# The tail of a GNN and LSTM kernel: pairs split among TensorE, GpSimd and VectorE, and the last step in halves

### Which function is being tuned?

```python
def _lstm_last(Wih, Whh, bih, bhh, xs):       # xs [windows, p, H]
    def step(carry, x_t):
        h, c = carry
        g = x_t @ Wih.T + h @ Whh.T + bias
        i, f, gg, o = jnp.split(g, 4, axis=-1)
        c = sigmoid(f) * c + sigmoid(i) * tanh(gg)
        h = sigmoid(o) * tanh(c)
        return ((h, c), None)
...
h = relu(einsum('ts,bsh->bth', adj, x @ Wg0 + bg0))
h = relu(einsum('ts,bsh->bth', adj, h @ Wg1 + bg1))
for p in range(1, 5):
    last = _lstm_last(Wih[p-1], Whh[p-1], ..., windows of p nodes of h)
    h = h.at[:, arange(nw) * p + (p - 1), :].set(last)
...
x = x + _L0_gnn_ref(relu(layernorm(x)), adj, W, a)
x = x + _L1_gnn_ref(relu(layernorm(x)), adj, ...)
```

### What was edited?

`SUMMED`, the pairs that TensorE adds in PSUM, goes from 8, 9 and 15 to 10 alone. Pairs 8 and 9 become `POOLED`: TensorE turns them, ScalarE copies them from PSUM to free rows of `lw`, and GpSimd adds x. The joins of the last round's third step go from VectorE to GpSimd. In the last step of group 1 the sigmoid of F, two cell operations, the tanh and `result_h` run in two halves of 256 columns; the first half of the result covers pairs 12 and 13, the second pairs 14 and 15. SyncE stores pair 11 ahead of pair 10, and `HALVED` is put in ascending order.

```diff
@@ -273,14 +278,21 @@
         WITHIN = PAIRS // 2
-        SUMMED = [8, 9, 15]
-        HALVED = [12, 13, 15, 14]
+        POOLED = [8, 9]
+        SUMMED = [10]
+        HALVED = [12, 13, 14, 15]
         def added(q):
             if q in SUMMED:
                 return e_out, SUMMED.index(q) + 1
-            return d_out, q + 1 - sum(e < q for e in SUMMED)
+            if q in POOLED:
+                return p_out, POOLED.index(q) + 1
+            return d_out, q + 1 - sum(e < q for e in SUMMED + POOLED)
+
+        def turned(q):
+
+            return q + 1 - sum(e < q for e in SUMMED)
         def bank_out(q):
@@ -320,6 +332,8 @@
         def acts_before(r, k):
             return act_base[r] + (0 if k == 0 else GATES + 5 * (k - 1))
+
+        HALVES = [slice(0, 256), slice(256, 512)]
         def window_cols(buf, r, par, k):
@@ -344,6 +358,15 @@
         result_of = [result[:, i, :] for result in (result0, result1) for i in range(2)]
+
+        def to_result(r, par, k, ins_of, c=slice(0, 4)):
+
+            to = result_of[chunk_of(r, par) // 8].rearrange("f (c b t) -> f c b t", c=4, b=2)
+            for q in range(3):
+                run = slice(2 * RUN[q], 2 * (RUN[q] + RUNS[q]))
+                ins = ins_of(to[:, c, :, 4 * q + k:N:12],
+                             lambda v: v[:, c, run].rearrange("f c (a b) -> f c b a", b=2))
+            return ins
         def wl(part, p, m):
@@ -371,7 +394,7 @@
                 sp.wait_ge(*added(q))
                 sp.dma_start(out_v[:, q * 4 + lo:q * 4 + hi, :], xs[:, q * 4 + lo:q * 4 + hi, :]).then_inc(stored, 16)
-            for q in range(PAIRS - len(HALVED)):
+            for q in list(range(WITHIN)) + [8, 9, 11, 10]:
                 store(q, 0, 4)
             for q in HALVED:
@@ -510,6 +533,16 @@
                         split_weights(*piece)
             nc.gpsimd.nop().then_inc(wl_ok, 1)
+            for par in range(2):
+                pool.wait_ge(c_lo[par], part_base[END] + LAST - 1)
+                hi, lo = (window_cols(h, END, par, LAST - 2).bitcast(fp32) for h in (h_hi, h_lo))
+                to_result(END, par, LAST - 2, lambda to, part: nc.gpsimd.tensor_tensor(to, part(hi), part(lo), ALU.add)
+                          ).then_inc(p_join, 1)
+            for n_, q in enumerate(POOLED):
+                pool.wait_ge(p_in, n_ + 1)
+                xq = xs[:, q * 4:q * 4 + 4, :].rearrange("p k f -> p (k f)")
+                nc.gpsimd.tensor_tensor(xq, lw[:, 0, n_, :], xq, ALU.add).then_inc(p_out, 1)
+
         @block.scalar
         def _(act):
             act.dma_start(wt[:, :], w_gat_t).then_inc(gat_w_in, 16)
@@ -644,6 +677,13 @@
                                      ACT.Tanh if g == G else ACT.Sigmoid,
                                      bias=bl[:, (p - 1) * GATES + g:(p - 1) * GATES + g + 1]
                                      ).then_inc(c_act[par], 1)
+
+            def forget_halves():
+                act.wait_ge(c_gate[1], gate_base[END] + 3 + 4 * (LAST - 2) + 3)
+                for h in HALVES:
+                    nc.scalar.activation(lw[:, 1, F, h], ps[:, 4 + F, h], ACT.Sigmoid,
+                                         bias=bl[:, (LAST - 1) * GATES + F:(LAST - 1) * GATES + F + 1]
+                                         ).then_inc(c_act[1], 1)
             for r in range(len(ROUNDS)):
                 p = steps_of(r)
@@ -660,11 +700,20 @@
                 for k in range(1, p):
                     for par in range(2):
                         for g in (I, G, F, O):
-                            gate(r, k, par, g)
+                            if (r, k, par, g) == (END, LAST - 1, 1, F):
+                                forget_halves()
+                            else:
+                                gate(r, k, par, g)
                         if (k, par) != (p - 1, 1):
                             cell_tanh(r, k, par)
-            cell_tanh(len(ROUNDS) - 1, LAST - 1, 1)
-
+            for n_, h in enumerate(HALVES):
+                act.wait_ge(last_cell, n_ + 1)
+                nc.scalar.activation(lw[:, 1, R_TC, h], lw[:, 1, R_C, h], ACT.Tanh).then_inc(c_act[1], 1)
+
+            for n_, q in enumerate(POOLED):
+
+                act.wait_ge(d_T, turned(q))
+                nc.scalar.activation(lw[:, 0, n_, :], ps[:, bank_out(q), :], ACT.Copy).then_inc(p_in, 1)
             for n_, q in enumerate(SUMMED):
                 act.wait_ge(e_sum, n_ + 1)
                 nc.scalar.activation(xs[:, q * 4:q * 4 + 4, :].rearrange("p k f -> p (k f)"), ps[:, bank_out(q), :],
@@ -881,15 +930,6 @@
                 nc.vector.tensor_tensor(lo, shaped(lw[:, par, R_H, :]), hi.bitcast(fp32), ALU.subtract
                                         ).then_inc(c_lo[par], 1)
-            def to_result(r, par, k, ins_of):
-
-                to = result_of[chunk_of(r, par) // 8].rearrange("f (c b t) -> f c b t", c=4, b=2)
-                for q in range(3):
-                    run = slice(2 * RUN[q], 2 * (RUN[q] + RUNS[q]))
-                    ins = ins_of(to[:, :, :, 4 * q + k:N:12],
-                                 lambda v: v[:, :, run].rearrange("f c (a b) -> f c b a", b=2))
-                return ins
-
             def result_h(r, par):
                 acts(r, LAST - 1, par, 5)
                 o, tc = (like_window(lw[:, par, n_, :], r, par) for n_ in (O, R_TC))
@@ -918,8 +958,28 @@
                 dve.wait_ge(c_fc[par], fc_base[r] + k)
                 nc.vector.tensor_tensor(c, c, ig, ALU.add).then_inc(c_cell[par], 1)
+            def last_cell_halves():
+
+                c, ig, f = (lw[:, 1, n_, :] for n_ in (R_C, R_IG, F))
+                acts(END, LAST - 1, 1, 2)
+                nc.vector.tensor_tensor(ig, lw[:, 1, I, :], lw[:, 1, G, :], ALU.mult).then_inc(c_ig[1], 1)
+                for n_, h in enumerate(HALVES):
+                    acts(END, LAST - 1, 1, 3 + n_)
+                    nc.vector.tensor_tensor(c[:, h], f[:, h], c[:, h], ALU.mult).then_inc(last_fc, 1)
+                    if n_ == 0:
+                        dve.wait_ge(c_ig[1], fc_base[END] + LAST - 1)
+                    dve.wait_ge(last_fc, n_ + 1)
+                    nc.vector.tensor_tensor(c[:, h], c[:, h], ig[:, h], ALU.add).then_inc(last_cell, 1)
+
+            def last_result_halves():
+                for n_ in range(2):
+                    acts(END, LAST - 1, 1, 6 + n_)
+                    o, tc = (like_window(lw[:, 1, v, :], END, 1) for v in (O, R_TC))
+                    to_result(END, 1, LAST - 1, lambda to, part: nc.vector.tensor_tensor(to, part(o), part(tc), ALU.mult),
+                              slice(2 * n_, 2 * n_ + 2)).then_inc(c_h[1], 1)
+
             def add_pair(q):
-                dve.wait_ge(d_T, added(q)[1])
+                dve.wait_ge(d_T, turned(q))
                 xq = xs[:, q * 4:q * 4 + 4, :].rearrange("p k f -> p (k f)")
                 nc.vector.tensor_tensor(xq, ps[:, bank_out(q), :], xq, ALU.add).then_inc(d_out, 1)
@@ -946,8 +1006,11 @@
                     for par in range(2):
                         if (k, par) == (0, 0):
                             continue
-                        cell(r, k, par)
-                        if p == LAST and k > 0:
+                        if (r, k, par) == (END, LAST - 1, 1):
+                            last_cell_halves()
+                        else:
+                            cell(r, k, par)
+                        if p == LAST and k > 0 and (r, k) != (END, LAST - 1):
                             join(r, k - 1, par)
                         if r == END and (k, par) == (0, 1):
                             add_pair(1)
@@ -962,9 +1025,9 @@
                         if r == END and (k, par) == (0, 1):
                             add_pair(2)
-            result_h(END, 1)
+            last_result_halves()
             for q in range(WITHIN, PAIRS):
-                if q not in SUMMED:
+                if q not in SUMMED + POOLED:
                     add_pair(q)
         @block.tensor
@@ -1213,22 +1276,21 @@
                 ins.then_inc(e_sum, 1)
-            pe.wait_ge(c_act[0], a_total - 1)
-            residual(8)
             pe.wait_ge(c_h[0], h_total)
-            sum_pair(8)
-            residual(9)
-            sum_pair(9)
-            transpose_pair(10)
+            pe.wait_ge(p_join, 1)
+            transpose_pair(8)
+            transpose_pair(9)
+            residual(10)
+            sum_pair(10)
             pe.wait_ge(d_out, WITHIN)
             transpose_pair(11)
-            pe.wait_ge(c_act[1], a_total - 1)
-            residual(15)
+            pe.wait_ge(p_join, 2)
             pe.wait_ge(c_h[1], h_total)
             transpose_pair(12)
-            sum_pair(15)
             transpose_pair(13)
+            pe.wait_ge(c_h[1], h_total + 1)
             transpose_pair(14)
+            transpose_pair(15)
 # ---- launch: one core; inputs laid out for the program, types as they come ----
```

(5 more changed lines are left out.)

### What does the profiler show before the change?

The page is one execution under the profiler, slowest core; times in us unless marked ns, Lnnn a source line. Parts: engine busy times, 40 slices in busy tenths (PEclk is TensorE's granted clock), DMA queues, the critical chain, the costliest instruction groups (busy, mean ns, idle before and its releaser), DMA issues.

```text
span 442.9 us, 7799 instructions
## 1 busy us (share of the span) xinstructions
PE 422.6 (95%) x2472; PEld 368.1 (83%) x2472; DVE 375.8 (85%) x994; ACT 312.5 (71%) x587; POOL 110.7 (25%) x209
## 2 busy tenths in 40 slices
PE   7679999979999999999999999999999999999995
PEld 6467888869888888888788888999999988887884
DVE  5999999998688888887678888878878789888995
ACT  3779999964777777777767766867767765575552
POOL 4578532313779676630000000000000000000000
PEclk9999999999999999999999999999999999999999
DMA  8920000000000000000000000000000000002116
GB/s 243 332 70 1 1 3 0 0 0 1 2 0 1 1 0 0 0 0 2 0 1 1 0 1 0 1 2 0 1 1 0 2 1 0 1 24 72 48 47 191
DMA packets 14213, 11.68 MB, mean 26 GB/s; under 512 B 1123, under 2 KB 12390, under 8 KB 13926
## 3 DMA queue, kind: packets, MB, share of 16 engines
q1 hardware_dynamic: 12118, 10.11, 7.6%
q10 hardware_dynamic: 2064, 1.18, 1.0%
HBM read 7.10 MB, written 4.19 MB: 25 GB/s over the span
## 4 chain that ended last, share of the span: by engine, by line
PE 78%; DVE 15%; issue 2%; ACT 2%; DMA 1%; DVEq 1%; ACTq 0%
PE ps L1052 48%; PE ps L1196 12%; PE ps L1200 6%; DVE score L768 4%; DVE score L734 3%; PE ps L1032 3%; DVE stats L683 2%; PE ps L1098 2%; DVE xs L782 1%; PE ps L1007 1%; PE ps L1044 1%; ACT work L643 1%; DVE stats L724 1%; PE ps L1143 1%; PE ps L1122 1%
## 5 line engine op out<-in xcount | busy, mean ns | idle before, releaser
L643 ACT ACTIVATE work<-ps,bl 128x512 f32<-128x512 f32 (+2 forms) x204 | 111.1, 628 | 26.7 <-PE ps L1200 19.3
L1052 PE MATMUL ps<-h_hi,wl_hi 128*128 128x512 f32 (+3 forms) x252 | 93.5, 371 | 0.9 <-DVE xs L924 0.8
L1052 PE MATMUL ps<-h_hi,wl_lo 128*128 128x512 f32 (+3 forms) x252 | 92.8, 368 | 0.0
L1052 PE MATMUL ps<-h_lo,wl_hi 128*128 128x512 f32 (+3 forms) x252 | 92.7, 368 | 0.0
L633 ACT ACTIVATE work<-work 128x512 f32<-128x512 f32 (+2 forms) x56 | 31.5, 571 | 45.4 <-DVE work L919 34.6
L496 POOL TENSOR_SCALAR v_norm<-xs,scale,shift 128x128 f32<-128x128 f32 x64 | 44.0, 701 | 42.8 <-DVE s_lo L844 36.4
L1052 PEld LDWEIGHTS ps<-h_hi,wl_hi 128*128 128x128 f32 x252 | 47.5, 188 | 8.3 <-issue 1.2
L1052 PEld LDWEIGHTS ps<-h_lo,wl_hi 128*128 128x128 f32 x252 | 47.4, 188 | 6.6
L1052 PEld LDWEIGHTS ps<-h_hi,wl_lo 128*128 128x128 f32 x252 | 47.5, 188 | 5.6
L1196 PE MATMUL ps<-s_hi,wl_hi 128*128 128x512 f32 (+2 forms) x144 | 51.7, 362 | 0.0
L1196 PE MATMUL ps<-s_hi,wl_lo 128*128 128x512 f32 (+2 forms) x144 | 51.2, 358 | 0.0
(11 more groups left out here) (137 smaller groups left out, 940.1 us busy)
## 6 DMA issues: line engine op xcount, KB each, us to landing
result<-xs SPq DMA_DIRECT2D x12, 256.0 KB, 2.3
work<-in_w_ih_t SPq DMA_DIRECT2D x1, 1024.0 KB, 10.5
work<-in_w_hh_t SPq DMA_DIRECT2D x1, 1024.0 KB, 9.5
xs<-in_x SPq DMA_DIRECT2D x2, 256.0 KB, 3.6
xs<-in_x SPq DMA_DIRECT2D x1, 512.0 KB, 5.8
result<-xs SPq DMA_DIRECT2D x4, 128.0 KB, 2.5
result<-xs ACTq DMA_DIRECT2D x4, 128.0 KB, 2.8
adj_raw<-in_adj ACTq DMA_DIRECT2D x1, 256.0 KB, 6.8
```

The source lines that it names most:

```text
L643: nc.scalar.activation(lw[:, par, g, 0:cols], ps[:, 4 * par + g, 0:cols], ACT.Tanh if g == G else ACT.Sigmoid, bias=bl[:, (p - 1) * GATES ...
L1052: ins = nc.tensor.matmul(dst, a, b, start=start and n_ == 0, stop=stop and n_ == 2)
```

### How fast was the old version?

| what | before |
|---|---|
| time, median of 3 runs | 445.54 us (444.96 to 447.07) |
| span of the profiled execution | 442.9 us |
| TensorE busy | 422.6 us (95%) |
| VectorE busy | 375.8 us (85%) |
| ScalarE busy | 312.5 us (71%) |
| GpSimd busy | 110.7 us (25%) |
| HBM read, written | 7.10 MB, 4.19 MB |
| granted TensorE clock | 1.000 |

### Faster or slower?

New time over old: 1.004, so close to no change.

| | before | after |
|---|---|---|
| median time | 445.11 us (444.60 to 447.07, 13 runs) | 447.10 us (446.29 to 448.89, 13 runs) |
| ratio | | 1.004, 95% interval 1.0025 to 1.0055 |
| span of the profiled execution | 442.9 us | 446.9 us (its time: 448.74 us) |
| TensorE, VectorE, ScalarE, GpSimd busy | 422.6, 375.8, 312.5, 110.7 us | 424.9, 376.3, 312.1, 118.4 us |

What follows compares the result with a forecast made beforehand. The prediction took the output transfer of the last eight pairs to bound the kernel. Pair 8 ready 1.5 us later, some 0.3 us of it coming back, gave +1.2 us: 446.7 us, range 445.2 to 448.0.

Steps and rivals of the forecast that it cites:

- the stream bounds the tail: Last eight pairs: output transfer with full DMA engines, 7.4 us at about 285 GB/s, bounds the end, set by pair 8's store.
- the last addition ends 1.8 us sooner: End of last step: joins moved off VectorE (1.1 us) and the halves end the last addition near 437.0 us, behind full DMA.
- pair 8 is stored 1.5 us later: First of the last eight stores: half tanhs, a 0.58 us copy and GpSimd's 1.4 us addition make pair 8 ready near 434.9.
- 0.3 us comes back: Start of the output stream: gaps before the change (share 0.62 in 434:435) would be filled, returning some 0.3 us.
- the sum: Whole kernel: pair 8's 1.5 us delay, of which some 0.3 us comes back, gives +1.2 us, 0.3% of the whole.
- the time stays within 0.5%: Whole kernel: +1.2 us, 0.3%, so within 0.5% of the time before, given a chance of 0.79.
- The rival: End of the kernel: last store's issue, not volume, ends the transfers; additions 1.8 us sooner give 443.7 us; faster by over 0.5%: 0.07.

### Why the prediction held, and which steps were off

The main cause of the slowdown: the outputs of pairs 8 to 15, 2.1 MB, leave in one stream that keeps the DMA engines full for nearly 8 us, and the change delays the start of that stream by 1.65 us, because pair 8, the first of it, now waits for a copy and then for an addition by GpSimd of 1.28 us. In what follows the tail is the time from a fixed mark (a pair of matmuls of the last step, the same in every kernel) to the end of the span, in one profiled execution of each kernel. Moving pairs 8 and 9 to GpSimd alone, with nothing else of the change, delayed the stream by 1.46 us and lengthened the tail by 1.65 us (ratio 1.0046, 1.0027 to 1.0065). Putting pairs 8 to 11 back, with the rest of the change kept, brought the tail from 1.91 us over that of the kernel before to 0.28 us over it (ratio 1.0012, 0.9994 to 1.0029).

- That the stream bounds the tail, and not the chain through TensorE and VectorE that the profile shows: right. The last addition ended 1.95 us sooner behind the mark and the kernel ended 1.91 us later. With pairs 8 to 11 as before and the rest kept, the last addition was 0.7 us sooner and the time did not change measurably.
- That the last addition ends 1.8 us sooner, through the joins moved off VectorE and the halves: close in size, and part of that is luck. With both kept and pairs 8 to 11 put back it ended only 0.7 us sooner. The other 1.3 us came with pairs 8 to 11, where TensorE turns 8 and 9 in 0.45 us each instead of summing them in 1.75 and VectorE adds one pair fewer; the prediction named no such gain.
- That pair 8 is stored 1.5 us later: the mechanism was right and the size slightly low, 1.65 us at the stream's start. GpSimd's addition was put at 1.4 us and took 1.28. The part left out was the joins moved to GpSimd. They were counted as a relief for VectorE, but while GpSimd worked VectorE's cell instructions took 0.94 to 1.12 us instead of 0.69, and 0.26 us of that reached ScalarE's last gates. With the joins back on VectorE the stream started 0.19 us sooner (0.23 us sooner in the pair of kernels without GpSimd's additions).
- That 0.3 us comes back because the stream of before starts with gaps: wrong in size. The share of 0.62 in 434:435 was read as gaps, but the stream began at 434.32 us, in the middle of that window; its one gap was 0.13 us long. That much did come back: 99% of the packets had ended 7.47 us after the stream's start, against 7.63 us before.
- What the sum had no term for is the end of the stream. The last 1% of the packets took 0.65 us in the changed kernel's profile and 0.16 us before, so the stream took 8.12 us where it took 7.79. The six other kernels that were tried, three of them with pairs 8 and 9 on GpSimd, showed 0.12 to 0.15 us there. So this is more likely a matter of that one execution than a cost of the change; the cause was not found. Without it the tail would have grown by about 1.5 us, an estimate from 1.65 less 0.13 us. The forecast was 1.2, and the interval of the measured ratio, 1.1 to 2.4 us, holds all three numbers.
- That the time stays within 0.5%: right, 1.004, though the interval's upper end is 1.0055.
- The rival, by which the last store's issue ends the kernel and the time falls by 1.8 us, is refuted by the same 1.95 us.

Beside GpSimd, VectorE was held up whole instructions at a time, and only in some of them. With the copy of pair 8 moved ahead of the half tanhs, a VectorE addition of 256 columns with both inputs in SBUF began 0.09 us behind GpSimd's addition and took 1.46 us instead of 0.42, ending 0.28 us after it, while GpSimd's kept its 1.27 us. VectorE's additions of a PSUM bank to x kept their pace beside GpSimd, five in 3.08 us; with GpSimd idle, six took 3.68. The Trainium skill, page "SBUF — State Buffer", section "SBUF: two separate sides", and under it "Who interferes with whom", says that a VectorE instruction with two SBUF inputs and a GpSimd instruction that reads SBUF exclude one another for a whole instruction, and that one SBUF input does not contend. Both halves of that agree with these rows, save that the wait ended a little sooner: 0.28 us is less than the addition's own 0.42.

Starting the stream sooner helps only while it is fed. With the copy moved ahead it started 1.53 us sooner, but a gap of 1.54 us opened behind the first pair. With pairs 8, 9 and 10 all summed by TensorE (1.75 us each against 0.45 us for a turned pair) it started 1.36 us sooner and stood still for 1.33 us. Neither gained anything that shows: their tails were 0.41 and 0.30 us shorter than the changed kernel's, which is no more than the late end of that kernel's stream.

### What carries over to other kernels?

Where a tail ends in a full DMA stream, work backwards from its first store: its start, its volume and its gaps are nearly all of the time, and a last result that is ready sooner only waits in the queue. Here the chain of waits didn't show this, since it followed the last store's data; the windows with the DMA share did. Read such a window in halves before calling a low share a gap: the transfer may only have started in the middle of it. Before work goes to an idle GpSimd, ask what it delays for whoever waits for it, and which VectorE instructions with two SBUF inputs run beside it: an idle engine isn't a free one.

### What was not expected of the hardware?

- A VectorE addition of 256 columns of 0.42 us took 1.46 us beside a GpSimd addition of 1.27 us; six `result` instructions of 88 columns took 3.24 us (with the joins on VectorE) instead of 1.20 us in the changed kernel, where they began 1.1 us ahead of GpSimd's additions.
- GpSimd's joins, three instructions of 168 or 176 columns with a strided output, took 2.74 and 3.13 us, 1.0 us each, partly beside VectorE's instructions, while its plain addition of 512 columns took 1.28 us. VectorE took 1.1 us for all three.
- Spans of the unchanged kernel differ by 3.5 us (442.6 to 446.1) between executions, with a granted clock of 0.984 to 1.000. A change of 2 us is read better from a tail laid on a common mark than from two spans, and one tail can still hold some 0.4 us of its own, as the late end of the changed kernel's stream shows. A 16 KB packet of the instruction queue took 0.93 us in the middle of that stream; the kernel with pairs 8 to 11 put back had one too, of 1.43 us across the stream's start, and no late end, so a link is not shown.
- The time of an execution was over 2.0 us longer than its span, by up to 3.5 us, in 23 of 49 executions of the four kernels in which GpSimd adds pairs 8 and 9, and in none of 94 executions of the others, the kernel before among them (at most 1.94 us). On average this adds 0.2 us to the changed kernel's time and up to 0.55 us to that of the same kernel with the joins back on VectorE, which no span or tail shows. The cause was not looked for.
